# First projection: all of x kept on chip and loaded at the start, local rows in chunks of 4, 4 and 2 tiles

**Trace summary.** How to read it: one execution, slowest core, us unless ns; L and a number is a source line. 1 busy time by engine, 2 the same in 40 slices (tenths; PEclk the granted TensorE clock), 3 DMA queues, 4 the chain that set the end, 5 groups by cost and what they waited for, 6 DMA issues and landing times. The chain is left out here.

```text
span 668.5 us, 11912 instructions; the slowest of 8 cores (656.3 to 668.5 us)
## 1 busy us (share of the span) xinstructions
PE 557.7 (83%) x4346; PEld 338.7 (51%) x4346; DVE 426.6 (64%) x1607; ACT 300.8 (45%) x542; POOL 161.6 (24%) x245
## 2 busy tenths in 40 slices
PE   3749845799999999999999997789981559998697
PEld 2428613344455555554555554557550346766475
DVE  4536575889978878878567751453621669883652
ACT  1414302445566666666677665124331024445341
POOL 2324410111011221221411676323433000000232
PEclk9769966989999999999999999689986559999899
DMA  5499995997043000000000000000578944000001
GB/s 153 94 166 149 80 82 101 164 188 190 10 155 104 2 1 2 2 2 1 2 1 2 3 4 1 0 1 0 46 89 127 174 102 118 2 3 4 1 17 63
DMA packets 38091, 40.23 MB, mean 60 GB/s; under 512 B 12798, under 2 KB 31726, under 8 KB 37906
## 3 DMA queue, kind: packets, MB, share of 16 engines
q1 hardware_dynamic: 36882, 39.31, 33.5%
q0 software_dynamic: 1152, 0.17, 0.2%
HBM read 26.91 MB, written 9.12 MB: 54 GB/s over the span
## 5 line engine op out<-in xcount | busy, mean ns | idle before, releaser
L938 ACT ACTIVATE full_probs<-full_pS 116x696 f32<-116x696 f32 (+4 forms) x320 | 186.3, 629 | 130.9 <-PE full_pS L866 111.0
L952 DVE TENSOR_REDUCE full_maxes<-full_pM 116x1 f32<-116x444 f32 (+7 forms) x261 | 145.8, 592 | 35.2 <-PE full_pM L828 33.1
L828 PE MATMUL full_pM<-full_k_local,full_q_local 117*116 117x401 bf16 (+10 forms) x352 | 118.2, 348 | 2.3 <-DVE full_maxes L961 1.4
L882 PE MATMUL full_pO<-full_probs,v_far 116*32 116x348 f32 (+4 forms) x1280 | 108.5, 411 | 0.2
L866 PE MATMUL full_pS<-full_q_local,full_k_local 120*116 120x348 bf16 (+4 forms) x512 | 104.3, 282 | 3.0 <-ACT full_probs L938 2.6
L961 DVE CUSTOM_DVE_ANT_0 masked<-full_pM,mask_wide 116x380 bf16<-116x380 f32 (+9 forms) x160 | 83.3, 528 | 28.6 <-issue 27.0
L828 PEld LDWEIGHTS full_pM<-full_k_local,full_q_local 117*116 117x116 bf16 x352 | 43.7, 129 | 66.4 <-DVE full_maxes L952 36.1
L866 PEld LDWEIGHTS full_pS<-full_q_local,full_k_local 120*116 120x116 bf16 (+1 forms) x512 | 63.3, 131 | 22.6 <-ACT full_probs L938 12.1
L1348 DVE CUSTOM_DVE_ANT_0 band_masked<-band_pM,mask_q 128x256 bf16<-128x256 f32 (+1 forms) x138 | 48.8, 404 | 15.6 <-issue 14.7
L1337 ACT ACTIVATE band_probs<-band_pS 128x1024 f32<-128x1024 f32 (+2 forms) x40 | 37.6, 942 | 42.4 <-PE band_pS L1273 42.0
L1232 PE MATMUL band_pM<-band_k_op,band_q_op 96*128 96x256 bf16 (+1 forms) x138 | 28.1, 300 | 20.5 <-DMA band_k_op<-k_parts 19.8
(11 more groups left out here) (200 smaller groups left out, 845.5 us busy)
## 6 DMA issues: line engine op xcount, KB each, us to landing
band_q_op<-q_parts SPq DMA_DIRECT2D x18, 145.0 KB, 3.3
band_k_op<-k_parts SPq DMA_DIRECT2D x18, 145.0 KB, 3.3
full_k_local<-k_parts SPq DMA_DIRECT2D x12, 200.5 KB
full_k_local<-k_parts SPq DMA_DIRECT2D x6, 401.0 KB
full_q_local<-q_parts SPq DMA_DIRECT2D x24, 72.5 KB
full_q_local<-q_parts SPq DMA_DIRECT2D x12, 145.0 KB
q_parts<-proj_b_parts SPq DMA_DIRECT2D x4, 348.0 KB, 9.1
k_parts<-proj_b_parts SPq DMA_DIRECT2D x4, 348.0 KB, 9.7
```

Source lines behind the costliest of these rows:

```text
L828: pe.matmul(bank[0:QW, 0:p.width], queries(s, h, p.tile * QW, QW, rows), keys(h, p.key, p.width, rows), start=True, stop=True).then_inc(ri ...
L882: mm = pe.matmul(pO[VW * h:VW * (h + 1), unit.lo:unit.width], v_sb[0:rows, unit.tile, g * HG + h], probs[0:rows, u % 2, h, unit.lo:unit.wi ...
L938: act.activation(probs[0:rows, u % 2, 2 * pair:2 * pair + 2, unit.lo:unit.width], pS[0:rows, pair, :, unit.lo:unit.width], ACT.Exp).then_i ...
L952: dve.reduce_max(out, bank[0:QW, 0:p.width], AX.X).then_inc(ring_read, 1)
```

**Old kernel.**

| | before |
|---|---|
| median of 2 runs | 667.69 us (666.19 to 669.19) |
| the profiled execution | 670.26 us, span of its slowest core 668.5 us |
| TensorE busy | 557.7 us, 83% of the span |
| VectorE busy | 426.6 us, 64% |
| ScalarE busy | 300.8 us, 45% |
| GpSimd busy | 161.6 us, 24% |
| mean granted TensorE clock of the slowest core | 0.913 |

**Reference program.**

```python
x = x + attn_a(layernorm(x), Wq, Wk, Wv, Wo)      # 16 heads of 16, causal, a linear bias by distance
x = x + ffn(layernorm(x), W_r, W_k, W_v, mu_r, mu_k)
x = x + attn_b(layernorm(x), Wq, bq, Wk, bk, Wv, bv)  # band of +-64 keys in blocks of 64
x = x + ffn(layernorm(x), W_r, W_k, W_v, mu_r, mu_k)
```

**Change tried.**

`xt` holds all 23 tiles of x in place of three buffers of four tiles. All chunks are loaded ahead of the first store, each with a semaphore of its own, and no load waits for a buffer any more. The ten local tiles are cut into three chunks in place of four, so there are 20 items in place of 24, and the widest chunk has 464 columns in place of 444. `parts_apart` has three slots in place of four, which makes 14 slots in all in place of 15.

```diff
-              Chunk(FAR, QW, 3), Chunk(FAR + 3 * QW, QW, 2), Chunk(FAR + QSEG, QW, 3), Chunk(FAR + QSEG + 3 * QW, QW, 2)]
+              Chunk(FAR, QW, 4), Chunk(FAR + 4 * QW, QW, 4), Chunk(FAR + 8 * QW, QW, 2)]
...
-    X_BUFFERS = 3
...
-    xt = sb("xt", [P, X_BUFFERS, NJ, C]) if x_tiles is None else None
+    xt = sb("xt", [P, X_TILES, C]) if x_tiles is None else None
...
-        x_loaded = [sem(f"x_loaded{i}") for i in range(X_BUFFERS)]
+        x_loaded = [sem(f"x_loaded{c}") for c in range(len(chunks))]
...
-            return xt[0:ch.width, c % X_BUFFERS, 0:ch.tiles]
+            first = x_column(chunks, c)
+            return xt[0:ch.width, first:first + ch.tiles]
...
-            sp.dma_start(xt[:, c % X_BUFFERS, 0:tiles], x_rows[:, first:first + tiles]
-                         ).then_inc(x_loaded[c % X_BUFFERS], 16)
+            sp.dma_start(xt[:, first:first + tiles], x_rows[:, first:first + tiles]).then_inc(x_loaded[c], 16)
...
-            for c in range(1, X_BUFFERS):
+            for c in range(1, len(chunks)):
                 load_x(c)
         for c, ch in enumerate(chunks):
-            if x_tiles is None and c + X_BUFFERS < len(chunks):
-
-                sp.wait_ge(xn_done, c + 1)
-                load_x(c + X_BUFFERS)
...
-            dve.wait_ge(x_loaded[c % X_BUFFERS], 16 * (c // X_BUFFERS + 1))
+            dve.wait_ge(x_loaded[c], 16)
...
-            parts_apart = sb("parts_apart", [P, 4, 3, widest_chunk], BF16, values)
+            parts_apart = sb("parts_apart", [P, 3, 3, widest_chunk], BF16, values)
```

**Predicted.** It took the fifth chunk's late x, idling TensorE 9.36 us, and DMA engines nearly full from 33 to 99 us as the bounds. Early x and fewer packets would start scores 15 us earlier: 668 - 15 = 653 us, range 645 to 663.

**Effect.** The kernel now needs 2.4% less time.

| | before | changed |
|---|---|---|
| median | 668.0 us (10 runs) | 650.89 us (11 runs) |
| ratio, 95% interval | | 0.9763 (0.9728 to 0.9798) |
| span of the slowest core in the profiled execution | 668.5 us | 647.7 us |
| mean span of the 8 cores | 662.2 us | 642.6 us |
| mean granted TensorE clock, 8 cores | 0.911 to 0.927 | 0.922 to 0.934 |

The change made the kernel 2.4% faster. Medians here are over all executions, while ratios leave out those in which one die took over 1% longer than the other at a lower clock, or which lay over 1.5% above the fastest; of the kernel with the new chunks alone, further down, only one execution in four was left, and it has no ratio.

What follows compares the result with a forecast made beforehand.

Steps and rivals of the forecast that it cites:

- Loading x first takes away the stall of TensorE, and the maxima leave near 84 us in place of 93.64: Before attention: with all x loaded up front, projection and lead pieces come about 9.5 us earlier, maxima near 84 us.
- x moved out of the crowded stretch frees 9 us of DMA work there: DMA, 33 to 99 us: 14 tiles, 1.8 MB, move to 12 to 21 us, 9 us of work at some 200 GB/s.
- Up to 10 us from a quarter fewer packets, if packets set the time of the stores: Local stores: 12 in place of 16, with longer rows; up to 10 us of some 45 if packets set their time.
- Scores near 91 us, 15 us earlier: Attention's start: store queue runs dry around 86 to 92 us, after the maxima; first scores near 91 us, 15 us earlier.
- What follows keeps the gain: After the first scores: the rest is serial, its loads issued when the stores end, so it keeps the 15 us.
- Its strongest counter-case, direct stores that keep the pace of the queue: Store queue: small direct stores set the pace, stores end near 105 us, time stays 667 us; chance 0.41 for within 2%.

**Why the prediction was right.**

The prediction was 653 us, in a range of 645 to 663; the changed kernel took 650.9 us, ratio 0.9763 (0.9728 to 0.9798). The main cause of the gain is that the fifth chunk's x no longer arrives late. With all else changed and this one load alone put back behind the first direct stores, the kernel took 665.5 us, where the changed one took 645.4 us on the same chip and the one before 668.4. By the ratios to the kernel before, 0.9932 and 0.9676, that load alone is worth about four fifths of the gain. On another chip two kernels that both kept all of x on chip and the old chunks, and differed only in where the loads stood, took 668.2 us with the loads late and 653.7 us with them early.

Point by point:

- **Loading x first takes away the stall of TensorE, and the maxima leave near 84 us in place of 93.64.** Right, and a little better: 81.34 us. The stall cost more than the 9.36 us of idle time on the slowest core that the prediction counted. It was 9.3 to 11.8 us over the eight cores. TensorE came back from it at a granted clock of 0.50, the lower of its two levels (1.2 GHz), and the 16 value matmuls behind it took 4.5 to 5.7 us. In the changed kernel they took 3.62 us at a granted clock of 1.00.
- **x moved out of the crowded stretch frees 9 us of DMA work there.** The count is wrong, and no run shows the term. It counted 14 tiles, but the four of the fourth chunk were loaded early in the kernel before as well, by a load that stood ahead of the first store; 10 tiles, 1.3 MB, stood in the stretch. Two kernels with the new chunks and a stall each, one with those 10 tiles between the stores and one with 4, had their stores landed at 94.5 and 94.6 us and their first scores at 107.6 and 106.5 us, in the mean of eight cores. So taking 6 tiles, 0.8 MB, out showed no gain at the stores and 1 us at the scores; but the two ran on different chips, so a small effect could hide there. Putting back the four tiles of the fifth chunk, which brings the stall back, moved the landed stores from 85.2 to 94.6 us. That the stores ended earlier in the changed kernel mainly because the projection made the parts earlier fits these numbers and wasn't shown apart. The rates quoted for the crowded stretch, 70 to 190 GB/s, were a misreading: between 33 and 99 us the slices of the kernel before have 66 to 216 GB/s.
- **Up to 10 us from a quarter fewer packets, if packets set the time of the stores.** The gain at the stores is about that size, but the count of packets is not its cause. With x early and the old chunks the stores had landed at 95.7 us and attention ended at 404.7 us; in two executions of the changed kernel, not run beside that one, it was 85.2 and 89.3 us, and 396.7 and 398.4 us. In kernel time the difference, 0.9785 of the time before against 0.9763 and 0.9676, is not clear of the noise. With x late, on one chip, the new chunks brought the landed stores from 102.5 to 94.5 us. With 3072 packets added by halving the long stores, the stores landed only 3 to 7 us later, and a packet took 77 ns in place of 96. That kernel also had 1536 packets more than the one with x early and the old chunks, and its stores landed 3.2 us sooner on the same chip. What else the new chunks gained wasn't separated. At the first scores they pay only after the stall is gone: with the new chunks alone and x late they came at 107.6 us, against 107.9 us in the kernel before and 102.6 us with x late and the old chunks on the same chip.
- **Scores near 91 us, 15 us earlier.** Right: 90.0 us in the mean of eight cores, 107.9 before, and 86.84 on the slowest core. The predicted order, stores dry "after the maxima", was right too, and it matters more than was seen. Where the stores finish first, the reloads of the local operands are issued ahead of the maxima, and the scores come 10 us after these again. The margin is thin, and here the prediction had luck: when the changed kernel was run again, the stores of two of its eight cores landed 0.7 and 1.2 us after the maxima left, and their scores came 10.5 and 9.1 us after these, against 4.3 to 5.9 us on the other six.
- **What follows keeps the gain.** Right: scores 17.9 us earlier, end of attention 18.4 us, spans 19.6 us, in the mean over the cores.
- **Its strongest counter-case, direct stores that keep the pace of the queue.** It did not come: the twelve direct stores of the third chunk were issued in 8.23 us in place of 9.86, and began at 37.27 us in place of 40.60.

What the sum left out is the clock. In the later executions, on two chips, the kernels with the stall often had pairs of cores with a mean granted clock of 0.88 to 0.90. Where the trace was read by single microseconds, such a core was granted 0.81 of full clock from soon after the stall to about 215 us. Such cores ended at 662 to 665 us in the mean, the others of the same kernels at 653 to 655 us, and since the kernel's time is that of its slowest core, one pair sets it: the kernel before took 662.02 us in its one execution without such a pair, and mostly 665 to 671 us with one. With x early no such pair was seen. In the one execution of the kernel before whose cores are on record in the first comparison, none was below 0.911 either, and its slower spans went with stores that landed at 109.0 us; whether its other executions there had such pairs is not known. So the right total is in part luck: it holds one term that no run bears out (x out of the store stretch), one for which the stated reason failed (packets), and one that was too small (the stall, which brought the clock and a part of the maxima's wait with it).

**What to carry to other kernels.**

A load that sits in program order behind stores is late by all the time that SyncE waits for their parts and issues them, however free its buffer is, and it then shares the DMA engines with them: the three tiles issued at 28.45 us in the kernel before were used from 42.64 us on. Move the loads ahead of the stores first, and look for more memory only where a buffer is really in use. Where the short transfer that the critical path needs shares the DMA engines with bulk, what counts is what stands in front of it when it is sent; finishing one bulk earlier helps only if no other bulk steps into its place. A gain from two changes is not their sum: at the first scores the new chunks paid once the stall was gone, and not before.

**What the runs showed of the hardware.**

A third level of the granted clock, 0.81, appeared in pairs of neighbouring cores. On core 0 of the kernel with room for all of x and its loads late, it held from 54 to about 215 us. On the two chips of the later runs, with the cores below a mean of 0.875 left out, mean clocks of 0.88 to 0.90 stood on 163 of 389 core spans of the four kernels with a stall of about 9 to 14 us near 40 us, and on none of 88 of the kernels without it. The first comparison adds 96 spans of the changed kernel and 8 of the kernel before, and none of these had it. That the stall brings it on is an association over these runs; how was not shown. The Trainium skill, TensorE: Matmul & The Clock Gate, section "Seeing it yourself", tells of a limiter at 13/16 of the clock that takes a whole die and holds while the load lasts. The level agrees (0.81). The reach does not: core 2 had 1.00 while core 0 of its die had 0.81. Nor does the hold: from 220 to 250 us core 0 was busy for 29.79 of 30 us, at 1.00.

The maxima, three DMAs of 4.5 KB, took 12.9 us from issue to the first scores in the kernel before and 5.5 us in the changed one. The difference went with what was queued ahead of them: 10.0 us also where the stores had landed 3.4 us before they left and the reloads had been issued.
